# Two-layer mixture-of-experts block around attention, first layer: powers before margin gathers, end-of-turn weights and splits after its results, third expert's W2 staged apart

## The chip, the cores and the metric

One core of one Trainium2 chip. The metric is the device time of the program in microseconds; lower is better. Three runs of the kernel before gave 655.52, 657.14 and 657.23 us, median 657.14.

## What is computed

Three steps on 4096 tokens of width 256 (8 x 512), all in float32 accuracy:

```
x = x + 0.5 * moe(layernorm(x))
x = x + attn(layernorm(x))     # exp features, per token: no mixing of tokens
x = x + 0.5 * moe(layernorm(x))

moe: logits = x @ wg (8 experts); each token goes to its best expert, up to
     capacity 641 per expert, in token order; tokens over capacity give 0
     y = gelu(x @ W1[e] + b1[e]) @ W2[e] + b2[e]   (256 -> 1024 -> 256)
     out = y * softmax(logits)[e]
```

With weights w = 1 / sum(exp(logit differences to the best)), the second factor is the softmax value of the chosen expert. In the first layer it is worked out per slot from the logits' margins to the best expert (a tanh form of the exponential and a reciprocal).

## The kernel before

Everything is written by hand, one instruction stream per engine, with semaphores between them. Matmuls run in three parts: each float32 operand is split into a high part (rounded to fp32r) and the low rest, and hi*hi, hi*lo, lo*hi are accumulated (`three`, L1371 to L1373). ScalarE makes the high parts, VectorE subtracts to get the low ones.

**Routing** first (to about 31 us): TensorE makes the logits, VectorE picks the expert and the slot, and `row_idx` holds the token row of each slot. `xs[:, b, j]` are the gathered tokens of expert e (b = e % 2) in tiles j = 0 to 5 of 128 slots (the sixth, the tail, has 2). Group 0 of an expert is tiles 0 and 1, group 1 the rest.

**Expert layers**: `for ffn in range(2)`, in each a prologue for expert 0 and then turns of one expert each (`turns`, L88). A turn has x (the expert whose layer 2 runs), y (the next, whose group 0 runs ahead through layer 1) and z (the one after y). Turn 0 of the first layer is the head turn (`head`): it also prepares the attention weights. On TensorE (from L1530) a turn is: layer 1 of x group 1, blocks 0 to 3; layer 2 of x tile 0; blocks 4, 5; transposes of y group 0 (`slots_t`, L1376); layer 2 tile 1; blocks 6, 7; layer 1 of y group 0, blocks 0 to 2; layer 2 tile 2; transposes of y group 1; blocks 3 to 5; layer 2 tile 3; blocks 6, 7; and layer 2 of tiles 4 and 5 only where the expert's token count reaches them (`layer2_tail`). The output of layer 2 goes to one of two banks, so that a tile waits until the result of the tile before the last is out (`e_ro`).

What each piece is on VectorE (L1137 on), in the names of the code:

- `slots_stats(y, gi)`: mean and variance of the group's tiles (L955, L959, L962). GpSimd then raises the variance to the power -0.5 (`slots_rstd`, L496), and `slots_z` (L998) scales the rows for the transposes. `slots_lo` (L1005) makes the low part of the transposed rows.
- `slots_margins(x)` (L972) multiplies the six tiles' logit margins by the power, ScalarE takes tanh (`slots_tanh`, L640), `slots_weights` (L979 to L987) makes the weights of the results. For experts 0 and 1 the margins come by gathers of their own (`gather_margins`, L486, semaphores `e_lg`); for the others they come with the tokens.
- `hidden` (L1014): the low part of a block of the hidden layer, behind ScalarE's gelu (L607) and high part (L613). Four buffers `hbuf` lie between, so gelu of a block waits for the low part of the fourth block before it.
- `result(x, j)` (L1027, L1035): weight times layer 2 plus residual, into `ro`; `result_tail` for tiles 4 and 5, with a branch.
- `w1_lo`, `w2_lo` (L934, L940): the low parts of the weights of the coming expert.

GpSimd issues the gathers of tokens (`gather`, L478), of margins (L486) and the scatters of results (`scatter`, L509), in the order of `results(ffn)` (L519 on): after `scatter(y)` of each tile it gathers the tile of the expert after the next. SyncE issues the weight loads: W1 into `raw1`, W2 into `raw2`. In the first layer `raw2` first holds the attention weights until `p_lo`, so W2 of experts 0 and 1 goes into `w2_first`, a piece of `arena`.

The attention phase follows the first expert layer and is not touched; the second expert layer uses the same turns with ffn = 1.

## Time and profile before

| | |
|---|---|
| median of three runs | 657.14 us (655.52 to 657.23) |
| the profiled execution's own time | 656.32 us |
| its span | 654.6 us |
| TensorE busy, granted clock | 92%, 0.975 of full |
| VectorE, ScalarE, GpSimd busy | 71%, 61%, 45% |
| first expert layer, from the first to the last matmul of its turns | about 38.7 to 284 us |

The span runs from the first to the last instruction of the core. TensorE's matmuls are pipelined, so its busy share overstates how hard it works; what counts here is where it has gaps and where its clock is lower. In the rows below an engine's idle time before an instruction stands in brackets, with the instruction that ended it.

### The profile page before, as it was taken

What the parts mean: (1) busy time and instruction counts of PE and PEld (TensorE: products, weight loads), DVE (VectorE), ACT (ScalarE), POOL (GpSimd) and SP (SyncE); (2) the same over time, 40 slices, a digit from 0 to 9 for tenths busy, and PEclk for the clock granted to TensorE, in tenths of its full rate; (3) what the DMA queues carried; (4) which work ended last, traced back from release to release, by engine and by line L of the source; (5) the groups of instructions that cost most, each with busy time, mean ns of one, the idle gap of its engine ahead of it and who ended that gap; (6) DMA issues with size and microseconds to landing.
All of it is one profiled execution on the core that took longest, in us unless ns stands there. A gap on an engine that the chain in (4) does not pass through costs nothing.

```text
span 654.6 us, 14869 instructions
## 1 busy us (share of the span) xinstructions
PE 603.6 (92%) x4615; PEld 577.4 (88%) x4616; DVE 462.4 (71%) x1229; ACT 400.6 (61%) x890; POOL 292.8 (45%) x299
## 2 busy tenths in 40 slices
PE   9979699899999899988999998689999999999993
PEld 9868699889989899968998987479999999999993
DVE  3867686878778797847788877448586686676841
ACT  0147465657657667645877775277568767577740
POOL 2074845456554753342342423342445765445222
PEclk9997989999999999998999999799999999999998
DMA  8369315235153341237012122333343442433000
GB/s 322 130 231 295 111 35 173 100 110 169 50 163 109 118 139 56 83 95 253 32 60 89 50 102 99 134 121 99 104 128 104 156 150 69 165 107 104 27 19 17
DMA packets 39624, 76.54 MB, mean 117 GB/s; under 512 B 13956, under 2 KB 28428, under 8 KB 34944
## 3 DMA queue, kind: packets, MB, share of 16 engines
q1 hardware_dynamic: 30464, 59.00, 27.5%
q0 software_dynamic: 9088, 16.66, 8.1%
q8 instruction: 35, 0.57, 0.3%
q14 instruction: 37, 0.30, 0.2%
HBM read 61.20 MB, written 23.72 MB: 130 GB/s over the span
## 4 chain that ended last, share of the span: by engine, by line
PE 69%; DVE 14%; issue 7%; POOL 3%; DMA 3%; ACT 2%; DVEq 0%; ACTq 0%; POOLq 0%; SPq 0%
PE bank L1371 20%; PE bank L1372 20%; PE bank L1373 20%; PE bank L1376 4%; PE bank L1386 2%; DVE stats L955 2%; DVE lo_part L1014 1%; ACT xe L607 1%; DVE xe L998 1%; POOL xe L478 1%; PE bank L1484 1%; POOL xe L486 1%; DVE w1l L934 1%; DMA xe<-lgt,row_idx 1%; POOL xe L496 1%
## 5 line engine op out<-in xcount | busy, mean ns | idle before, releaser
L607 ACT ACTIVATE xe<-bank,b1s 128x256 f32<-128x256 f32 (+1 forms) x256 | 126.8, 495 | 96.1 <-PE bank L1373 91.6
L1371 PE MATMUL bank<-w2h,hi_part 128*128 128x256 f32 (+1 forms) x584 | 166.4, 285 | 5.6 <-DVE xe L1035 3.4
L1372 PE MATMUL bank<-w2l,hi_part 128*128 128x256 f32 (+1 forms) x584 | 165.2, 283 | 0.0
L1373 PE MATMUL bank<-w2h,lo_part 128*128 128x256 f32 (+1 forms) x584 | 164.8, 282 | 0.0
L1014 DVE TENSOR_TENSOR lo_part<-xe,hi_part 128x256 fp32r<-128x256 f32 (+1 forms) x256 | 109.4, 452 | 77.6 <-ACT hi_part L613 75.9
L1371 PE MATMUL bank<-zth,w1h 128*128 128x256 f32 (+1 forms) x512 | 154.4, 302 | 4.2 <-DVE ztl L1005 4.1
L1373 PE MATMUL bank<-zth,w1l 128*128 128x256 f32 (+1 forms) x512 | 153.4, 300 | 0.0
L1372 PE MATMUL bank<-ztl,w1h 128*128 128x256 f32 (+1 forms) x512 | 152.8, 298 | 0.0
L613 ACT CAST hi_part<-xe 128x256 fp32r<-128x256 f32 (+1 forms) x256 | 110.4, 431 | 12.0 <-ACT xe L607 1.9
L1371 PEld LDWEIGHTS bank<-w2h,hi_part 128*128 128x128 f32 (+1 forms) x584 | 109.1, 187 | 7.3 <-issue 2.8
L1373 PEld LDWEIGHTS bank<-w2h,lo_part 128*128 128x128 f32 (+1 forms) x584 | 108.8, 186 | 0.5
L1372 PEld LDWEIGHTS bank<-w2l,hi_part 128*128 128x128 f32 (+1 forms) x584 | 108.5, 186 | 0.5
L1371 PEld LDWEIGHTS bank<-zth,w1h 128*128 128x128 f32 x512 | 98.7, 193 | 5.5 <-DVE ztl L1005 3.5
L1373 PEld LDWEIGHTS bank<-zth,w1l 128*128 128x128 f32 x512 | 98.5, 192 | 0.0
L1372 PEld LDWEIGHTS bank<-ztl,w1h 128*128 128x128 f32 x512 | 98.5, 192 | 0.0
L509 POOL DMA_INDIRECT out<-xe,row_idx x48 | 51.7, 1078 | 103.4 <-DVE xe L1035 78.0
L509 POOL DMA_INDIRECT xl<-xe,row_idx x48 | 53.8, 1120 | 81.5 <-DVE xe L1035 51.9
L478 POOL DMA_INDIRECT xe<-xg,row_idx x48 | 57.6, 1201 | 19.8 <-issue 14.1
L1035 DVE SCALAR_TENSOR_TENSOR xe<-bank,xe 128x256 f32<-128x256 f32 x73 | 35.3, 483 | 32.5 <-PE bank L1373 25.2
L569 POOL TENSOR_TENSOR arena<-arena 128x256 f32<-128x256 f32 x32 | 23.4, 732 | 71.6 <-ACT arena L733 71.6
L620 ACT CAST zth<-bank 128x256 fp32r<-128x256 f32 (+1 forms) x64 | 24.1, 429 | 44.0 <-PE bank L1376 39.2
L998 DVE TENSOR_SCALAR xe<-xe 128x256 f32<-128x256 f32 x96 | 34.5, 415 | 16.5 <-issue 8.4
(181 smaller groups left out, 1098.1 us busy)
## 6 DMA issues: line engine op xcount, KB each, us to landing
raw<-w SPq DMA_DIRECT2D x30, 1024.0 KB
xe<-x_t SPq DMA_DIRECT2D x16, 256.0 KB, 4.9
xl<-x SPq DMA_DIRECT2D x4, 1024.0 KB, 8.7
out<-xe SPq DMA_DIRECT2D x8, 512.0 KB, 2.9
xe<-xl SPq DMA_DIRECT2D x7, 512.0 KB, 7.1
xg<-xe SPq DMA_DIRECT2D x3, 1072.0 KB, 5.1
xe<-b SPq DMA_DIRECT2D x16, 128.0 KB, 3.1
arena<-w SPq DMA_DIRECT2D x2, 1024.0 KB
```

Of the source, the lines that this page charges most:

```text
L478: g_.indirect_dma_start(out=xs[0:rows, b, j, 0:width], out_offset=None, in_=table, in_offset=bass.IndirectOffsetOnAxis(ap=row_idx[0:rows, ...
L509: g_.indirect_dma_start(out=(xl, out)[ffn], out_offset=bass.IndirectOffsetOnAxis(ap=row_idx[0:rows, e * ST + j:e * ST + j + 1], axis=0), i ...
L607: s_.activation(h, bank[2 + i % 4][:, 0:c1 - c0], ACT.Gelu, bias=b1s[:, x.b, f:f + 1]).then_inc(e_g, 1)
L613: s_.copy(hh[:, f, c0:c1], h).then_inc(e_hh, 1)
L620: s_.copy(zth[:, k, c0:c1], bank[k][:, 0:c1 - c0]).then_inc(e_zh, 1)
L998: v_.tensor_scalar(zs[0:rows, j - t0, :], xs[0:rows, b, j, 0:D], xs[0:rows, b, j, MEAN:MEAN + 1], xs[0:rows, b, j, RSTD:RSTD + 1], ALU.sub ...
L1014: v_.tensor_tensor(hl[:, f, c0:c1], hbuf[:, i % NH, 0:c1 - c0], hh[:, f, c0:c1].bitcast(F32), ALU.subtract).then_inc(e_hl, 1)
L1035: v_.scalar_tensor_tensor(out=ro[0:rows, p % NRO, 0:D], in0=bank[6 + p % 2][0:rows, 0:D], scalar=w, in1=xb[0:rows, p % 2, :], op0=ALU.mult ...
L1371: t_.matmul(o, ah, bh, start=first, stop=False)
L1372: t_.matmul(o, ah, bl, start=False, stop=False)
L1373: return t_.matmul(o, al, bh, start=False, stop=last)
L1376: return t_.transpose(o, a, ident[0:rows, 0:rows])
```

## The change

In the first expert layer alone (ffn = 0):

- GpSimd: the power of expert 0's group 1 stands before the six margin gathers of expert 0, not after two of them. The margin gathers of expert 1, three of which stood before the first scatter and three at the third, now stand three before the third and three before the fourth scatter. In each turn the power of y's group 1 stands before the second scatter, not before the third.
- VectorE: the statistics of expert 1's group 0 move from the head turn to the end of the prologue. In every turn the statistics of y's group 1 move ahead of `result(x, 1)` and of blocks 6 and 7 of the hidden layer. `result_tail` moves ahead of `slots_weights`, `w1_lo` and, in the head turn, the low parts of the attention weights.
- SyncE, ScalarE, VectorE: W2 of expert 2 (the third) is staged in `w2_first` too; the wait for `p_lo` moves to the load of expert 3's W2. `head` is now 1 in turn 0, 2 in turn 1 and 0 elsewhere.

```diff
--- before.py
+++ after.py
@@ -89,15 +89,15 @@
 
     def pair(i, head):
         yield Turn(ffn, i, 0), Turn(ffn, i, 1), Turn(ffn, i + 1, 0), head
-        yield Turn(ffn, i, 1), Turn(ffn, i + 1, 0), Turn(ffn, i + 1, 1), False
+        yield Turn(ffn, i, 1), Turn(ffn, i + 1, 0), Turn(ffn, i + 1, 1), 2 * head
 
     if ffn == 0:
-        yield from pair(0, True)
+        yield from pair(0, 1)
     with engine.Fori(1 - ffn, E // 2 - 1) as i:
-        yield from pair(i, False)
+        yield from pair(i, 0)
     i = E // 2 - 1
-    yield Turn(ffn, i, 0), Turn(ffn, i, 1), None, False
-    yield Turn(ffn, i, 1), Turn(ffn + 1, 0, 0), None, False
+    yield Turn(ffn, i, 0), Turn(ffn, i, 1), None, 0
+    yield Turn(ffn, i, 1), Turn(ffn + 1, 0, 0), None, 0
 
 
 def tile_at(ffn, e, p):
@@ -393,10 +393,10 @@
                         sp.dma_start(xl_rows[:, part, D:VW], lgt_rows[:, part]).then_inc(s_copy, 16)
                     weights2(Turn(0, 0, 1), w2_first)
                     weights1(Turn(0, 1, 0))
-                    sp.wait_ge(p_lo, 1)
-                    weights2(Turn(0, 1, 0))
+                    weights2(Turn(0, 1, 0), w2_first)
                     biases(Turn(0, 1, 0))
                     weights1(Turn(0, 1, 1))
+                    sp.wait_ge(p_lo, 1)
                     weights2(Turn(0, 1, 1))
                     biases(Turn(0, 1, 1))
                 else:
@@ -524,17 +524,13 @@
                         gather(0, 0, j)
                     for j in range(GA):
                         gather(0, 1, j)
+                    slots_rstd(0, 1)
                     pool.wait_ge(s_lg, 16 * PN)
-                    for j in range(GA):
-                        gather_margins(0, j)
-                    slots_rstd(0, 1)
-                    for j in range(GA, ST):
+                    for j in range(ST):
                         gather_margins(0, j)
                     slots_rstd(1, 0)
                     for j in range(GA, ST):
                         gather(0, 1, j)
-                    for j in range(ST // 2):
-                        gather_margins(1, j)
                     pool.wait_ge(s_copy, 16 * C)
                 else:
                     for e in range(EC):
@@ -546,11 +542,11 @@
                 for y in range(first, end + 2):
                     if y < end:
                         e, p = y // NY % E, y % NY
-                        if ffn == 0 and p == GA and e + 1 < E:
+                        if ffn == 0 and p == 1 and e + 1 < E:
                             slots_rstd(e + 1, 1)
-                            if e == 0:
-                                for j in range(ST // 2, ST):
-                                    gather_margins(1, j)
+                        if ffn == 0 and e == 0 and p in (2, 3):
+                            for j in range((p - 2) * ST // 2, (p - 1) * ST // 2):
+                                gather_margins(1, j)
                         if ffn == 0 and p == SURE and e + EC < E:
                             slots_rstd(e + EC, 0)
                         scatter(ffn, y)
@@ -677,11 +673,11 @@
                             w2_hi(y, k)
                         second(act, count, gelu, x, range(2, 8))
                         continue
-                    ahead = ffn == 0 and not head
+                    ahead = ffn == 0 and head != 1
                     if not last and not ahead:
                         w1_hi(y, 0)
                     second(act, count, gelu, x, range(0, 4))
-                    if head:
+                    if head == 1:
                         slots_tanh(x)
                     if not last and not ahead:
                         w1_hi(y, 1)
@@ -691,7 +687,7 @@
                         continue
                     slots_hi(y, 0)
                     staged = w2_first if head else raw2
-                    if head:
+                    if head == 1:
                         act.wait_ge(p_w, 1)
                         s_.copy(wqh[:], shifted[:, :, 0:2 * D])
                         s_.copy(wvh[:, :, 0:D], shifted[:, :, 2 * D:3 * D]).then_inc(p_hi, 1)
@@ -1137,6 +1133,7 @@
                 if ffn == 0:
                     for k in range(KD):
                         w2_lo(first, k, w2_first)
+                    slots_stats(Turn(0, 0, 1), 0)
                 dve.wait_ge(rt_used, 5 * (ffn + 1))
                 for x, y, z, head in turns(ffn, dve):
                     last = x.closing
@@ -1156,10 +1153,9 @@
                         result(x, 3)
                         result_tail(x, count, SURE)
                         continue
-                    if head:
+                    if head == 1:
                         second(dve, count, hidden, x, range(0, 2))
                         slots_margins(x, e_lg)
-                        slots_stats(y, 0)
                         second(dve, count, hidden, x, range(2, 4))
                         slots_weights(x)
                     else:
@@ -1174,7 +1170,7 @@
                         result(x, 3, ST - 1)
                         continue
                     staged = w2_first if head else raw2
-                    ahead = ffn == 0 and not head
+                    ahead = ffn == 0 and head != 1
                     slots_z(y, 0, ffn)
                     if not ahead:
                         w1_lo(y, 0)
@@ -1183,10 +1179,11 @@
                     slots_lo(y, 0)
                     if not ahead:
                         w1_lo(y, 1)
+                    if ffn == 0:
+                        slots_stats(y, 1)
                     result(x, 1)
                     second(dve, count, hidden, x, range(6, 8))
                     if ffn == 0:
-                        slots_stats(y, 1)
                         hidden(y, 0, range(0, 3))
                         slots_z(y, 1, ffn)
                     else:
@@ -1198,7 +1195,7 @@
                         slots_lo(y, 1)
                         w2_lo(y, 0, staged)
                         w2_lo(y, 1, staged)
-                        slots_margins(y, e_lg if head else None)
+                        slots_margins(y, e_lg if head == 1 else None)
                     else:
                         w2_lo(y, 1)
                         slots_lo(y, 1)
@@ -1207,12 +1204,13 @@
                     if ffn == 0 and z:
                         slots_stats(z, 0)
                     hidden(y, 0, range(6, 8))
+                    result_tail(x, count, SURE)
                     if ffn == 0:
                         slots_weights(y)
                         if z:
                             for k in range(KD):
                                 w1_lo(z, k)
-                    if head:
+                    if head == 1:
                         dve.wait_ge(p_hi, 1)
                         dve.wait_ge(p_w, 1)
                         dve.wait_ge(p_bo, 1)
@@ -1224,7 +1222,6 @@
                                 (bor[P // 2:P, :], bo_s[P // 2:P, :], bor[P // 2:P, :])):
                             q = v_.tensor_tensor(lo, full, hi.bitcast(F32), ALU.subtract)
                         q.then_inc(p_lo, 1)
-                    result_tail(x, count, SURE)
                 if ffn == 1:
                     break
```

In the order of the instructions the change shows at these two places. GpSimd, from the last gathers ahead of turn 0 to its fourth scatter (L509), before (`xl<-xe` are scatters, `xe<-xl` gathers of tokens, `xe<-lgt` gathers of margins):

```order
L486 DMA xe<-lgt,row_idx 128x8 x3
L509 DMA xl<-xe,row_idx 4096x264
L478 DMA xe<-xl,row_idx 128x264
L509 DMA xl<-xe,row_idx 4096x264
L478 DMA xe<-xl,row_idx 128x264
L496 TENSOR_TENSOR xe<-xe,half 128x4
L486 DMA xe<-lgt,row_idx 128x8 x2
L486 DMA xe<-lgt,row_idx 2x8
L509 DMA xl<-xe,row_idx 4096x264
L478 DMA xe<-xl,row_idx 128x264
L509 DMA xl<-xe,row_idx 4096x264
```

The same place now, from the first scatter on:

```order
L509 DMA xl<-xe,row_idx 4096x264
L478 DMA xe<-xl,row_idx 128x264
L496 TENSOR_TENSOR xe<-xe,half 128x4
L509 DMA xl<-xe,row_idx 4096x264
L478 DMA xe<-xl,row_idx 128x264
L486 DMA xe<-lgt,row_idx 128x8 x3
L509 DMA xl<-xe,row_idx 4096x264
L478 DMA xe<-xl,row_idx 128x264
L486 DMA xe<-lgt,row_idx 128x8 x2
L486 DMA xe<-lgt,row_idx 2x8
L509 DMA xl<-xe,row_idx 4096x264
L478 DMA xe<-xl,row_idx 128x264
```

All six margin gathers of expert 1 stand behind the second scatter; the power of its second group (`128x4`) has moved up one scatter.

VectorE at the end of turn 0: the low parts of W1 (L934), of the attention weights (L1225) and the results of tiles 4 and 5 (L1027, L1035), before:

```order
L934 TENSOR_TENSOR w1l<-raw,w1h 128x1024 x2
L1225 TENSOR_TENSOR wql<-raw,wqh 128x1024
L1225 TENSOR_TENSOR wvl<-raw,wvh 128x2x256
L1225 TENSOR_TENSOR wvl<-wgc,wvh 128x2x8
L1225 TENSOR_TENSOR wol<-arena,woh 128x2x10
L1225 TENSOR_TENSOR bor<-arena,bor 64x266
L1039 COMPARE_AND_BRANCH
L1027 SCALAR_TENSOR_TENSOR xe<-xe 128x256
L1035 SCALAR_TENSOR_TENSOR xe<-bank,xe 128x256
L1039 COMPARE_AND_BRANCH
L1027 SCALAR_TENSOR_TENSOR xe<-xe 2x256
L1035 SCALAR_TENSOR_TENSOR xe<-bank,xe 2x256
```

and now, from the result of tile 5 (L1031) on, with the weights (L975 to L983):

```order
L1031 SCALAR_TENSOR_TENSOR xe<-bank,xe 2x256
L1035 UNCONDITIONAL_BRANCH
L1039 UNCONDITIONAL_BRANCH x2
L975 TENSOR_SCALAR odds<-odds 128x48
L977 RECIPROCAL odds<-odds 128x48
L979 TENSOR_REDUCE total_w<-odds 128x6
L981 TENSOR_SCALAR total_w<-total_w 128x6
L983 RECIPROCAL xe<-total_w 128x6
L930 TENSOR_TENSOR w1l<-raw,w1h 128x1024 x2
L1223 TENSOR_TENSOR wql<-raw,wqh 128x1024
L1223 TENSOR_TENSOR wvl<-raw,wvh 128x2x256
```

The results stand before the weights, the low parts of W1 (L930) and of the attention weights (L1223), not behind them.

## Rows read from the trace of the kernel before

**Rows 1.** The page, busy time (share of the span) and instructions of each engine.
```profile
PE 603.6 (92%) x4615; PEld 577.4 (88%) x4616; DVE 462.4 (71%) x1229; ACT 400.6 (61%) x890; POOL 292.8 (45%) x299
```

**Rows 2.** TensorE's waits, 104 to 285 us: line, releaser, us in total, times, longest.
```profile
PE bank L1376 <- DVE xe L998: 4.9, 8, 1.0
PE bank L1371 <- DVE xe L1035: 2.0, 2, 1.3
PE bank L1371 <- DVEq L1048: 1.2, 1, 1.2
```

**Rows 3.** Timeline of TensorE: start, us, line, operation, [idle before <- releaser].
```profile
48.86 0.45 PE L1376 MATMUL bank<-ident,xe 128*128 128x128 f32 x1 [2.89 <-DVE xe L998]
...
63.90 0.56 PE L1376 MATMUL bank<-ident,xe 128*128 128x128 f32 x3 [0.46 <-DVE xe L998]
...
79.66 1.74 PE L1376 MATMUL bank<-ident,xe 128*128 128x128 f32 x6 [5.11 <-DVE xe L998]
...
98.97 0.36 PE L1371 MATMUL bank<-w2h,hi_part 128*128 128x256 f32 x1 [1.41 <-DVE xe L1035]
...
104.02 0.49 PE L1376 MATMUL bank<-ident,xe 128*128 128x128 f32 x3
```

**Rows 4.** Windows: busy us (count) by engine, granted clock, DMA share, GB/s.
```profile
79.00:87.00 8.00, 7.34 (x35) 6.67 (x36) 6.71 (x14) 3.65 (x9) 6.51 (x6) 0.57 0.09 27
298.00:302.00 4.00, 4.00 (x20) 3.70 (x19) 2.65 (x14) 1.80 (x5) 1.42 (x2) 0.57 1.09 355
```

**Rows 5.** Timeline of GpSimd and VectorE, 53 to 64 us.
```profile
53.69 1.00 POOL L486 DMA_INDIRECT xe<-lgt,row_idx  x1 [0.31 <-issue]
...
59.71 0.21 DVE L972 TENSOR_TENSOR odds<-xe 128x48 f32<-128x48 f32 x1 [0.80 <-DMA xe<-lgt,row_idx]
...
63.34 0.73 DVE L998 TENSOR_SCALAR xe<-xe 128x256 f32<-128x256 f32 x2
```

**Rows 6.** Timeline of VectorE, then of GpSimd, 68 to 86 us.
```profile
68.77 0.48 DVE L1027 SCALAR_TENSOR_TENSOR xe<-xe 128x256 f32<-128x256 f32 x1
...
71.24 1.40 DVE L955 BATCH_NORM_STATS2 stats<-xe 128x6 f32<-128x256 f32 x4
...
73.21 0.17 DVE L962 TENSOR_SCALAR xe<-xe 128x4 f32<-128x4 f32 x1
...
83.19 1.22 DVE L940 TENSOR_TENSOR w2l<-arena,w2h 128x1024 fp32r<-128x1024 f32 x1
...
74.06 1.23 POOL L478 DMA_INDIRECT xe<-xl,row_idx  x1 [0.30 <-issue]
...
77.94 1.06 POOL L496 TENSOR_TENSOR xe<-xe,half 128x4 f32<-128x4 f32 x1
...
83.48 1.83 POOL L509 DMA_INDIRECT xl<-xe,row_idx  x1 [0.30 <-issue]
85.62 1.30 POOL L478 DMA_INDIRECT xe<-xl,row_idx  x1 [0.30 <-issue]
```

**Rows 7.** Timeline of VectorE, 85 to 102 us.
```profile
85.46 0.20 DVE L972 TENSOR_TENSOR odds<-xe 128x48 f32<-128x48 f32 x1
...
89.13 0.48 DVE L1035 SCALAR_TENSOR_TENSOR xe<-bank,xe 128x256 f32<-128x256 f32 x1 [1.49 <-PE bank L1373]
...
91.85 0.18 DVE L979 TENSOR_SCALAR odds<-odds 128x48 f32<-128x48 f32 x1
...
95.34 1.22 DVE L1225 TENSOR_TENSOR wql<-raw,wqh 128x1024 fp32r<-128x1024 f32 x1
...
101.59 0.93 DVE L998 TENSOR_SCALAR xe<-xe 128x256 f32<-128x256 f32 x2
```

**Rows 8.** The tile lgt: time of its transfers to landing.
```profile
DMA to landing us min/median/max: 1.4/6.9/10.0
```

**Rows 9.** Timeline of VectorE at 115 and 130 us.
```profile
115.05 1.06 DVE L998 TENSOR_SCALAR xe<-xe 128x256 f32<-128x256 f32 x3 [0.33 <-issue]
...
130.46 0.76 DVE L1014 TENSOR_TENSOR lo_part<-xe,hi_part 128x256 fp32r<-128x256 f32 x2 [1.28 <-ACT hi_part L613]
```

## The prediction

> **What bounds the kernel now.** I read the page first: TensorE is busy 92% of the span, so a microsecond counts where TensorE stands still or runs at the lower clock [rows 1]. Then TensorE's waits in the first expert layer from 104 us on: 4.9 us in eight waits for VectorE's scaled rows (line 998), 2.0 us for its results (L1035) and 1.2 us for the branch behind them (L1048), 8.1 us in all [rows 2]. Then TensorE's timeline before 104 us, where turn 0 lies: 2.89 us idle before the transposes at 48.86 and 5.11 us before those at 79.66, both for line 998, and 1.41 us before layer 2 of expert 1 at 98.97 [rows 3]. Then the granted clock: a mean of 0.57 from 79 to 87 us, that is 8 x 0.43 = 3.4 us of TensorE's time gone just behind the long pause, and 4 x 0.43 = 1.7 us from 298 to 302, where pauses of the middle phase lie ahead of it [rows 4]. The levels there are 1.2 and 2.4 GHz. Last, who held line 998 back: the variance of expert 1's second group was done at 73.21 + 0.17 = 73.38, but GpSimd raised it to its power only at 77.94, since the gathers and scatters of its queue came first; VectorE had nothing to do meanwhile [rows 6].
>
> **Part 1, the powers ahead of the margin gathers (start of turn 0).** The power of expert 0's second group passes two margin gathers. At GpSimd's step of about 1.5 us (below) that is up to 3 us, less what its variance is not yet there for; it may move by 1.5 to 2.5 us, the pause before 48.86 shrinks below 1.5 us and the lower clock behind it should go. But this gain ends at a wait that the change leaves: VectorE needs all six margins of expert 0 for the weights. The last was issued at 53.69 and taken at 59.71 after 0.80 us of idleness for it, so it landed 6.0 us after its issue, with the copies in flight [rows 5]. The six now stand behind the power, so the last goes out about 0.5 us later and lands at 60.2. From the margins to the scaled rows of expert 1 VectorE took 63.34 - 59.71 = 3.6 us [rows 5]. Of it, 1.2 us are statistics of two tiles (four took 73.38 - 71.24 = 2.1 [rows 6]); they move ahead of turn 0, into a stretch where VectorE waits anyway, and I cost them there at nothing. The scaled rows start at 60.2 + 0.1 + 2.4 = 62.6 or so, the transposes at 63.1 instead of 63.90 [rows 3]. **All that the first pause gives is 0.8 us**; TensorE arrives earlier and waits some 2.5 us. If the clock falls there, it costs little, since what follows is paced by GpSimd.
>
> **Part 2, turn 0.** The second statistics pass one result and two pieces of the hidden layer, 71.24 - 68.77 = 2.5 us [rows 6]. Their variance came 73.38 - 63.34 = 10.0 us behind the start of the scaled rows, now 7.5, at 70.1. The power follows at once, the pause of 5.11 us and the 3.4 us of clock behind it go. Against it, the two hidden pieces are 2.1 us later, and TensorE waits about 1 us for the last before layer 2 of tile 2.
>
> The new cost is in GpSimd's queue. All six margin gathers of expert 1 now stand behind the second and third scatter, three and three. From 74.06 to 85.62 seven steps of that queue and one power of 1.06 us took 11.6 us, so a gather or scatter is a step of (11.6 - 1.1) / 7 = 1.5 us [rows 6]. After the power (70.1 to 71.2) nine steps pass before the last margin gather is issued: scatter, gather, three margins, scatter, gather, two margins. It goes out at 71.3 + 9 x 1.5 = 84.8. Its landing lies between 1.4 us, the shortest of these gathers [rows 8], and the 6.0 us of part 1; I take 2.6, near the low end, since the DMA share is down to 0.09 there [rows 4]: **87.4 us**. VectorE is done with the low parts of W2 by about 81 and stands still for 6 us at the margins. ScalarE's tanh and its last two hidden pieces stand behind it. TensorE has work ahead and loses 1 to 2 us there, and nearly 2 us before layer 2 of expert 1, whose bank waits for the last result.
>
> VectorE then has three pieces, one result, statistics and two pieces; before, these and their waits ran from 85.46 to 91.85, 6.4 us, of which 1.49 us were a wait for TensorE and some 0.8 other waits that are over by then [rows 7]: 4.1 us, to 91.5. What follows before the next scaled rows is the same work in another order: before, weights, low parts of W1, five attention splits, results, branch, four hidden pieces, from 91.85 to the scalings at 101.59 and 0.5 us on to their first transpose [rows 7], 10.3 us. Hence the transposes of expert 2 come at 91.5 + 10.3 = 101.8 instead of 104.02 [rows 3]. **Turn 0 with its prologue gives 2.2 us.** Layer 2 of expert 1 starts at 92.6, TensorE is through it and its two pieces 104.02 - 98.97 = 5.1 us later, at 97.7, and pauses 4 us. A pause of that size was followed by the lower clock at 79 us; I take **a loss of 2.5 us**, between 1.7 and 3.4 [rows 4]. The Trainium skill (TensorE: Matmul & The Clock Gate, HAM oscillation) says the same against this change: an array that pauses long between bursts falls to half rate each time. By it both new pauses pay; by the rows only the second has no cover.
>
> The Trainium skill (GPSIMD Engine Reference, Specifications) says that GpSimd shares its SBUF interfaces with VectorE and contends with two-input instructions. The trace agrees where a scatter of 1.83 us at 83.48 lies over two subtractions of W2 at 83.19, against 1.00 for a margin gather at 53.69 [rows 5]. By that rule GpSimd's steps behind an idle VectorE shrink toward 1.3 us (1.00 and a pause of 0.3), the last margins come 9 x 0.2 = 1.8 us sooner and the time is 1.8 us lower. The sum does without it.
>
> **Part 3, the other turns.** Results now come before weights and low parts of W1, which are 95.34 - 91.85 = 3.5 us of VectorE [rows 7], so the waits for L1035 and L1048 go (3.2 us). The statistics of the second group fill a wait of VectorE for ScalarE, so the scaled rows (115.05 in turn 1, [rows 9]) come over 1 us earlier than TensorE's waits of up to 1.0 us there. Of these 4.9 us I leave 0.7, waits of 0.2 us from one tile to the next and a rest. **Gain 8.1 - 0.7 = 7.4 us.** What covers the 3.5 us now is VectorE's wait of 1.28 us at 130.46 [rows 9] and the layer 2 of a tail tile; that is the cover to watch.
>
> **Part 4, expert 2's W2 staged apart.** Its load no longer waits for the attention splits and goes out as soon as expert 1's W2 is split. ScalarE did not wait for it before, so nothing is won; it only keeps the later splits from mattering. The next load into that buffer has more than half a turn.
>
> **Sum:** 2.2 - 2.5 + 7.4 = 7.1 us, from the profiled execution's own time of 656.3 us (span 654.6, so 1.7 us lie around it and are not touched) to 649.2, say 649. That execution is 0.8 us below the median of the three runs, 657.14.
>
> **Rivals.**
> 1. *The margins do not bind.* If GpSimd and the landings are quick, VectorE goes on at about 81 instead of 87.4, turn 0 gives 8 us instead of 2.2, and no pause brings the clock down: 656.3 - 8 - 7.4 = 641. Against it: GpSimd would have to be done six us, or four steps, sooner.
> 2. *The later turns keep their waits for scaled rows*, because something other than the statistics holds them (VectorE must still pass three hidden pieces, which may wait for ScalarE): 4.9 us stay, 649 + 4.9 = 654. Against it: at 115.05 VectorE started 0.33 us after it was free, as the power came late [rows 9].
> 3. *VectorE becomes the bound of every turn, and the kernel is slower.* At the end of each turn it waits for TensorE's tail tile with 3.5 us of work behind it, which before filled that time. If only the 1.28 us cover it, each of six turns loses 2.2 us: 649 + 13.3 = 662. It decides from a loss of 1.7 us a turn on. For it: VectorE is busy most of a turn. Against it: four of the eight experts have no tail tile, and the work before the tail keeps VectorE busy until TensorE has nearly done it.
> 4. *The change does nothing in turn 0*: the margins' waits eat its 2.2 us too and the new clock loss stays: 649 + 2.2 = 651. It lies inside the forecast's own range and has its chance there.
>
> **How the numbers follow.** Forecast 0.75, rival 1 0.08, rival 2 0.12, rival 3 0.05. The forecast's own range is 645 to 654 (a landing of 1.4 to 6.0 us moves it by -1.2 to +3.4, the clock by 0.8 to 0.9 either way, the steady gain by 1). The range of 8 in 10 takes in rival 1's edge and rival 2: 641.5 to 655. A measurement of this kernel tells 0.3%, 2 us, from no change. Faster by more: 0.73 of the forecast's 0.75, rival 1, and half of rival 2: 0.87. Within: 0.08. Slower: 0.05.
>
> **What would show it.** In the changed profile: no pause over 1.5 us near 48; a pause of 2 to 3 us before expert 1's first transposes, VectorE idle for the margins; no pause near 79; VectorE idle some 6 us for the second margins between 81 and 87; a pause of about 4 us near 101 and a clock near 0.5 behind it; from there to the end of the layer under 1.5 us of waits. Wrong would be: no wait for the second margins (rival 1), waits for line 994 (the old 998) of over 3 us after 104 (rival 2), or pauses before the first transposes of each turn (rival 3).

## The result and the profile after

The changed kernel took 649.11 us (median of four runs, 647.88 to 649.87), the kernel before 656.93 in the same session: a ratio of 0.9883, 95% interval 0.9859 to 0.9907. The prediction was 649.0 with a range of 641.5 to 655. The sum came out right; several of its terms did not, and the largest error, in the prologue, left no mark in this one number.

The page of the changed kernel, busy time by engine, answers to [rows 1]:

```profile
PE 602.3 (93%) x4615; PEld 578.8 (89%) x4616; DVE 461.3 (71%) x1229; ACT 400.3 (62%) x890; POOL 294.0 (45%) x299
```

TensorE does the same work, and the span fell from 654.6 to 648.1 us. TensorE's waits from the transposes of expert 2 to the end of the layer (100 to 278 us; line, releaser, total, times, longest) answer to [rows 2]. L994, L1010 and L1031 are the old 998, 1014 and 1035:

```profile
PE bank L1373 <- DVE xe L994: 5.8, 3, 3.5
PE bank L1368 <- DVE lo_part L1010: 1.5, 2, 0.9
```

The waits for results and for the branch are gone, and of eight waits for scaled rows three are left. One of them, of 3.54 us, stands before expert 2's first transposes, so 2.3 + 1.5 = 3.8 us lie in the later turns, against 8.1 before. TensorE's timeline answers to [rows 3]:

```profile
46.62 0.67 PE L1373 MATMUL bank<-ident,xe 128*128 128x128 f32 x4
...
63.52 0.67 PE L1373 MATMUL bank<-ident,xe 128*128 128x128 f32 x4 [4.08 <-DVE xe L994]
...
75.52 1.21 PE L1373 MATMUL bank<-ident,xe 128*128 128x128 f32 x8
...
91.89 0.36 PE L1368 MATMUL bank<-w2h,hi_part 128*128 128x256 f32 x1 [1.39 <-DVE xe L1031]
...
100.63 0.67 PE L1373 MATMUL bank<-ident,xe 128*128 128x128 f32 x4 [3.54 <-DVE xe L994]
...
186.58 0.82 PE L1373 MATMUL bank<-ident,xe 128*128 128x128 f32 x4 [1.87 <-DVE xe L994]
```

The pauses of 2.89 and 5.11 us are gone. New are 4.08 us before expert 1's first transposes, 3.54 before expert 2's, and 1.87 in a later turn. Windows (busy by engine, clock, DMA share, GB/s) show the granted clock behind these three, as [rows 4] did for the old pauses:

```profile
63.00:71.00 8.00, 7.47 (x45) 7.45 (x46) 7.74 (x22) 5.55 (x11) 2.79 (x3) 0.79 0.46 146
...
100.00:108.00 8.00, 7.37 (x44) 7.34 (x45) 6.08 (x21) 3.76 (x8) 4.19 (x4) 0.79 0.14 42
182.00:190.00 8.00, 6.12 (x39) 5.59 (x38) 5.28 (x15) 6.39 (x15) 2.85 (x3) 0.82 0.41 132
```

The timeline of GpSimd (first five rows) and VectorE (the rest) answers to [rows 5 to 7]. It holds both waits for margins:

```profile
44.81 1.15 POOL L496 TENSOR_TENSOR xe<-xe,half 128x4 f32<-128x4 f32 x1 [1.05 <-DVE xe L958]
...
54.85 0.95 POOL L486 DMA_INDIRECT xe<-lgt,row_idx  x1 [0.30 <-issue]
...
70.63 1.21 POOL L496 TENSOR_TENSOR xe<-xe,half 128x4 f32<-128x4 f32 x1 [1.24 <-DVE xe L958]
72.27 1.10 POOL L509 DMA_INDIRECT xl<-xe,row_idx  x1 [0.43 <-issue]
...
84.61 0.94 POOL L486 DMA_INDIRECT xe<-lgt,row_idx  x1 [0.30 <-issue]
...
60.64 0.21 DVE L968 TENSOR_TENSOR odds<-xe 128x48 f32<-128x48 f32 x1 [4.30 <-DMA xe<-lgt,row_idx]
...
70.37 0.17 DVE L958 TENSOR_SCALAR xe<-xe 128x4 f32<-128x4 f32 x1
...
86.76 0.21 DVE L968 TENSOR_TENSOR odds<-xe 128x48 f32<-128x48 f32 x1 [6.18 <-DMA xe<-lgt,row_idx]
...
100.08 0.73 DVE L994 TENSOR_SCALAR xe<-xe 128x256 f32<-128x256 f32 x2
```

VectorE stands 4.30 us at expert 0's margins and 6.18 us at expert 1's, and takes up the latter 2.15 us after their last gather was issued.

**Where the 6.5 us between the two profiled executions went** (656.32 and 649.84): 0.75 us is routing, which the change does not touch and which ends at 40.70 us in one and 39.95 in the other. From the first layer 1 to expert 2's transposes 63.3 us became 60.7, which gives 2.6. From there to the first transposes of the middle phase 182.85 us (104.02 to 286.87) became 179.65, which gives 3.2. The rest is equal to 0.1 us. A second profiled execution of the changed kernel (after_again below, 647.79 us) gives 0.3, 3.5 and 5.3 us for the same three, so one profile fixes each of these parts to about 2 us only.

### The profile page after: what moved, and what is told of

It is laid out like the page before. It is cut to its first block, busy times and chain, and to the rows that moved or that the text cites. A ratio compares the mean times of both kernels' runs of the same rounds, so it can differ in the third digit from the quotient of the medians.

```text
span 648.1 us, 14869 instructions
## 1 busy us (share of the span) xinstructions
PE 602.3 (93%) x4615; PEld 578.8 (89%) x4616; DVE 461.3 (71%) x1229; ACT 400.3 (62%) x890; POOL 294.0 (45%) x299
## 4 chain that ended last, share of the span: by engine, by line
PE 71%; DVE 10%; issue 7%; POOL 5%; ACT 3%; DMA 3%; DVEq 0%; POOLq 0%; ACTq 0%
PE bank L1368 21%; PE bank L1369 20%; PE bank L1370 20%; PE bank L1373 4%; PE bank L1383 2%; POOL xe L478 2%; POOL xe L486 2%; ACT xe L603 1%; DVE lo_part L1010 1%; DMA xe<-lgt,row_idx 1%; DMA xe<-xl,row_idx 1%; PE bank L1481 1%; PE bank L1444 1%; DVE stats L951 1%; POOL xl L509 1%
## 5 line engine op out<-in xcount | busy, mean ns | idle before, releaser
L1368 PE MATMUL bank<-w2h,hi_part 128*128 128x256 f32 (+1 forms) x584 | 168.3, 288 | 3.8 <-DVE lo_part L1010 1.5
L1369 PE MATMUL bank<-w2l,hi_part 128*128 128x256 f32 (+1 forms) x584 | 167.1, 286 | 0.0
L1370 PE MATMUL bank<-w2h,lo_part 128*128 128x256 f32 (+1 forms) x584 | 166.8, 286 | 0.0
L1010 DVE TENSOR_TENSOR lo_part<-xe,hi_part 128x256 fp32r<-128x256 f32 (+1 forms) x256 | 109.6, 452 | 68.2 <-ACT hi_part L609 67.0
L1368 PEld LDWEIGHTS bank<-w2h,hi_part 128*128 128x128 f32 (+1 forms) x584 | 111.3, 191 | 5.3 <-issue 3.5
L1370 PEld LDWEIGHTS bank<-w2h,lo_part 128*128 128x128 f32 (+1 forms) x584 | 110.9, 190 | 0.5
L1369 PEld LDWEIGHTS bank<-w2l,hi_part 128*128 128x128 f32 (+1 forms) x584 | 110.7, 190 | 0.5
L509 POOL DMA_INDIRECT out<-xe,row_idx x48 | 51.0, 1063 | 104.2 <-DVE xe L1031 79.2
L509 POOL DMA_INDIRECT xl<-xe,row_idx x48 | 52.7, 1097 | 82.2 <-DVE xe L1031 66.1
L1031 DVE SCALAR_TENSOR_TENSOR xe<-bank,xe 128x256 f32<-128x256 f32 x73 | 35.3, 484 | 31.0 <-PE bank L1370 23.3
L565 POOL TENSOR_TENSOR arena<-arena 128x256 f32<-128x256 f32 x32 | 23.4, 732 | 71.9 <-ACT arena L729 71.9
L478 POOL DMA_INDIRECT xe<-xl,row_idx x36 | 43.5, 1208 | 11.0 <-issue 10.1
```

The lines of the kernel that those rows point to most:

```text
L478: g_.indirect_dma_start(out=xs[0:rows, b, j, 0:width], out_offset=None, in_=table, in_offset=bass.IndirectOffsetOnAxis(ap=row_idx[0:rows, ...
L509: g_.indirect_dma_start(out=(xl, out)[ffn], out_offset=bass.IndirectOffsetOnAxis(ap=row_idx[0:rows, e * ST + j:e * ST + j + 1], axis=0), i ...
L565: g_.tensor_tensor(sq[:, t % 2, 0:D], sq[:, t % 2, 0:D], sq[:, t % 2, D:2 * D], ALU.add).then_inc(a_pair, 1)
L1010: v_.tensor_tensor(hl[:, f, c0:c1], hbuf[:, i % NH, 0:c1 - c0], hh[:, f, c0:c1].bitcast(F32), ALU.subtract).then_inc(e_hl, 1)
L1031: v_.scalar_tensor_tensor(out=ro[0:rows, p % NRO, 0:D], in0=bank[6 + p % 2][0:rows, 0:D], scalar=w, in1=xb[0:rows, p % 2, :], op0=ALU.mult ...
L1368: t_.matmul(o, ah, bh, start=first, stop=False)
```

## The experiments

Each of the twelve kernels was timed in several rounds beside the kernel before. "From layer 1" counts each profiled execution's time from the first layer 1 matmul of expert 0, so that routing drops out. The last two columns are the stretch from expert 2's transposes to the middle phase, and the pause in it that the changed kernel has at 186.58.

| kernel | median us | ratio to before (95%) | expert 1's transposes, group 0 and 1, from layer 1 | expert 2's, from layer 1 | later turns | pause |
|---|---|---|---|---|---|---|
| before | 656.42 to 657.35, by session | 1 | 23.2, 39.0 | 63.3 | 182.9 | none |
| b_tail | 655.09 | 0.9969 (0.9954 to 0.9983) | 23.9, 39.7 | 62.5 | 183.5 | 1.86 |
| b_stats | 651.07 | 0.9905 (0.9884 to 0.9926) | 24.0, 37.0 | 63.5 | 178.4 | none |
| b_both | 645.71 | 0.9828 (0.9802 to 0.9854) | 23.8, 36.8 | 58.3 | 178.3 | 1.86 |
| b_prologue | 651.39 | 0.9912 (0.9899 to 0.9926) | 24.0, 36.9 | 58.9 | 183.1 | 0.18 |
| both_stats0 | 642.96 | 0.9788 (0.9776 to 0.9801) | 22.6, 34.5 | 55.3 | 175.9 | 1.21 |
| the change | 649.11 | 0.9883 (0.9859 to 0.9907) | 23.6, 35.6 | 60.7 | 179.7 | 1.87 |
| after_again | 648.09 | 0.9873 (0.9847 to 0.9898) | 23.1, 34.9 | 59.8 | 177.6 | 1.76 |
| m0_early | 649.45 | 0.9896 (0.9861 to 0.9931) | 23.0, 35.1 | 59.9 | 180.6 | 1.86 |
| m3_early | 643.74 | 0.9799 (0.9780 to 0.9818) | 24.2, 36.2 | 56.4 | 178.0 | 1.86 |
| m3_raw2 | 644.65 | 0.9803 (0.9789 to 0.9817) | 23.3, 35.3 | 55.5 | 178.2 | 1.87 |
| a_raw2 | 647.18 | 0.9852 (0.9827 to 0.9877) | 23.4, 35.4 | 60.4 | 177.1 | 1.20 |
| a_warm | 648.43 | 0.9885 (0.9869 to 0.9902) | 23.2, 35.1 | 61.5 | 175.6 | 1.10 |
| m3_warm | 644.57 | 0.9815 (0.9792 to 0.9837) | 24.0, 36.0 | 58.6 | 175.3 | 0.76 |

### First: what binds in turn 0

**m3_early**, three of expert 1's margins ahead of the first scatter:

```diff
+                    for j in range(ST // 2):
+                        gather_margins(1, j)
                     pool.wait_ge(s_copy, 16 * C)
...
-                        if ffn == 0 and e == 0 and p in (2, 3):
-                            for j in range((p - 2) * ST // 2, (p - 1) * ST // 2):
+                        if ffn == 0 and e == 0 and p == 2:
+                            for j in range(ST // 2, ST):
```

> The changed kernel with three of expert 1's margin gathers ahead of the first scatter, in the 4.5 us in which GpSimd waits for the first result, and the other three ahead of the third scatter. Theory: in the changed kernel VectorE's 6.2 us wait for expert 1's margins (until 86.8) is what holds the end of turn 0. Then here the margins land before VectorE asks for them at about 80.6, the pause before expert 2's transposes (3.5 us, at 100.6) is under 1.5 us, they come at about 95, the clock does not fall there, and the time is 5 to 7 us under the changed kernel's 649.1: 642 to 644. Rival: VectorE's own work at the turn's end (weights, W1, attention splits) sets that place; then less than 1 us is won.

Measured 643.74. GpSimd's, VectorE's and TensorE's timelines of m3_early (one row each):

```profile
79.05 0.95 POOL L486 DMA_INDIRECT xe<-lgt,row_idx  x1 [0.30 <-issue]
```
```profile
81.79 0.26 DVE L970 TENSOR_TENSOR odds<-xe 128x48 f32<-128x48 f32 x1
```
```profile
96.89 0.67 PE L1375 MATMUL bank<-ident,xe 128*128 128x128 f32 x4 [0.24 <-DVE xe L996]
```

The last margin leaves at 79.05, VectorE takes the margins at 81.79 without waiting, and the 3.54 us pause is 0.24. The ratios differ by 5.5 us (0.9883 and 0.9799). Two kernels further down, a_raw2 and m3_raw2, differ by the place of the same gathers alone and give 3.2 us (0.9852 and 0.9803, intervals apart). It is shown that the place of these gathers costs the change between 3 and 5.5 us. GpSimd had nothing else to do where m3_early issues the first three: in the changed kernel it is idle for 4.53 us before its first scatter.

**m0_early**, expert 0's margins ahead of expert 1's first token gathers, and the first statistics back in turn 0:

```diff
-                    for j in range(GA):
-                        gather(0, 1, j)
-                    slots_rstd(0, 1)
                     pool.wait_ge(s_lg, 16 * PN)
-                    for j in range(ST):
+                    for j in range(ST - 2):
                         gather_margins(0, j)
+                    slots_rstd(0, 1)
+                    for j in range(ST - 2, ST):
+                        gather_margins(0, j)
+                    for j in range(GA):
+                        gather(0, 1, j)
```

> The changed kernel with expert 0's margin gathers ahead of expert 1's first two token gathers (four ahead of the power, two behind it), and expert 1's first statistics back in the head turn, since their tokens now land later. Theory: VectorE's 4.3 us wait until 60.6 for expert 0's margins hides what the earlier power gives. Then the margins land by about 55, expert 1's first transposes come at 60.5 to 61.5 instead of 63.5, everything of turn 0 behind them is 2 us earlier, and the time is about 647. Rival: the 4 MB of copies in flight hold whichever transfer is issued, expert 1's tokens now land late and the transposes stay at 63 or later: 649 to 650.

Measured 649.45: the theory missed, and the rival's 649 to 650 came. The margins are no longer waited for, but the power comes late again and TensorE's 2.88 us pause is back at 48.24. VectorE now waits 0.65 us for expert 1's tokens instead, as the rival said, and behind them GpSimd stands 6.38 us for expert 1's first variance. The waits were traded, and expert 1's transposes come at 23.0 from layer 1, where the change's two profiles have 23.6 and 23.1. The late second margins then end turn 0 as before (pause 3.54).

### The parts of the change one by one

**b_tail**, the kernel before with the tail's result ahead of weights and splits:

```diff
                     hidden(y, 0, range(6, 8))
+                    result_tail(x, count, SURE)
                     if ffn == 0:
                         slots_weights(y)
...
                         q.then_inc(p_lo, 1)
-                    result_tail(x, count, SURE)
```

> The kernel before with one part of the change: results of tiles 4 and 5 ahead of weights, low parts of W1 and the attention splits. Theory: TensorE's waits for results and for the branch behind them (1.4 us at 98.97, 3.2 us after 104) go, the waits for scaled rows (4.9 us after 104) and turn 0's pauses stay: 656.9 - 4 = 653. Rival: the 3.5 us of VectorE's work that now follow the results make the next transposes late instead, 0 to 1 us won: 656 to 657.

Measured 655.09, between the theory's 653 and the rival's 656 to 657. TensorE's waits, 100 to 270 us:

```profile
PE bank L1376 <- DVE xe L998: 7.5, 11, 1.9
```

The 3.2 us for results and branch of [rows 2] went, and those for scaled rows rose from 4.9 to 7.5. Most of the gain became another wait, and the later turns are no shorter (183.5 and 182.9 us): behind the new pause of 1.86 us the granted clock was 0.79 from 188 to 196 us, 8 x 0.21 = 1.7 us more.

**b_stats**, the kernel before with the second group's statistics ahead of the result, and its power ahead of the second scatter:

```diff
                         w1_lo(y, 1)
+                    if ffn == 0:
+                        slots_stats(y, 1)
                     result(x, 1)
...
-                        if ffn == 0 and p == GA and e + 1 < E:
+                        if ffn == 0 and p == 1 and e + 1 < E:
                             slots_rstd(e + 1, 1)
```

> The kernel before, with only the statistics of each turn's second group ahead of the result (as in the change) and GpSimd's power one gather earlier; the margin gathers stay where they were (three ahead of the first scatter). My theory: later turns' waits for scaled rows are the larger part of the steady gain, so about 3 us between the transposes of expert 2 and the middle phase, and in turn 0 the 5.1 us pause before expert 1's second transposes shrinks, giving 3 to 4 us more: 649 to 650. Rival (statistics earlier give nothing, TensorE then waits for the results or for ScalarE): 654 to 656.

Measured 651.07, a little above what was expected, and not by the parts that were expected. Two rows of TensorE's timeline:

```profile
76.61 0.67 PE L1377 MATMUL bank<-ident,xe 128*128 128x128 f32 x4 [0.85 <-DVE xe L998]
...
95.51 0.55 PE L1372 MATMUL bank<-w2h,hi_part 128*128 128x256 f32 x1 [3.43 <-DVE xe L1035]
```

The 5.11 us pause is 0.85, but a pause of 3.43 us for a result takes its place, and expert 2's transposes come no earlier than before (63.5 and 63.3). All of the gain is in the later turns.

**b_both**, the two edits together.

> The kernel before with the two edits of the turn's order together (tail results ahead of weights and splits; statistics ahead of the result), and nothing of the prologue, the margins or the third expert's staging. If the two edits add up and the prologue and the margin order of the change cost more than they give: 643 to 648, clearly under the changed kernel. If the margin order and the prologue of the change pay for themselves: 650 or more.

Measured 645.71. By the ratios the edits give 2.0 and 6.2 us alone and 11.3 together (of 657 us). TensorE's timeline of b_both, to be held against b_stats:

```profile
76.49 0.67 PE L1377 MATMUL bank<-ident,xe 128*128 128x128 f32 x4 [0.79 <-DVE xe L998]
...
97.99 0.67 PE L1377 MATMUL bank<-ident,xe 128*128 128x128 f32 x4 [1.06 <-DVE xe L998]
```

The 5.11 us pause is gone as in b_stats, and so is the 3.43 us pause that took its place there. The surplus lies in turn 0 alone: expert 2's transposes come 0.8 us earlier with one edit, 0.2 later with the other and 5.0 earlier with both, as each takes away the wait into which the other's gain would go. In the later turns b_both's 178.3 us are no less than the 178.4 of b_stats: beside the statistics the tail's edit gave nothing there, with a pause of 1.86 us and a clock of 0.79 behind it (180 to 188 us) that b_stats does not have.

b_both's ratio also lies below both measurements of the full change (0.9883, whose interval it does not touch, and 0.9873, whose interval overlaps by a little). Hence **the rest of the change costs time beside these two edits**, and m3_early says which part: the margins of expert 1. b_both's place for them is m3_early's.

**b_prologue**, the kernel before with the two edits of the prologue alone:

```diff
+                    slots_rstd(0, 1)
                     pool.wait_ge(s_lg, 16 * PN)
-                    for j in range(GA):
-                        gather_margins(0, j)
-                    slots_rstd(0, 1)
-                    for j in range(GA, ST):
+                    for j in range(ST):
                         gather_margins(0, j)
...
+                    slots_stats(Turn(0, 0, 1), 0)
...
                         slots_margins(x, e_lg)
-                        slots_stats(y, 0)
```

> The kernel before, with only the two edits of the prologue: expert 0's second power ahead of its margin gathers, and the statistics of expert 1's first group ahead of turn 0. By the term of my sum: 0.8 us less, 656. By what the changed kernel's trace shows (the transposes of expert 1 no earlier against the first layer 1 than before): no gain or 0.4 us of loss, 656.5 to 657.5, with a pause of about 4 us before those transposes in place of 2.9 and 0.5 us.

Measured 651.39: both expectations miss by about 5 us, though the transposes of expert 1 are no earlier, just as the second one said (24.0, a pause of 4.42 us). The gain comes one pause later. GpSimd's timeline before and in b_prologue, at expert 1's first power, and TensorE's of b_prologue:

```profile
61.28 1.02 POOL L496 TENSOR_TENSOR xe<-xe,half 128x2 f32<-128x2 f32 x1 [6.59 <-DVE xe L962]
62.47 1.10 POOL L478 DMA_INDIRECT xe<-x,row_idx  x1 [0.17 <-issue]
```
```profile
55.76 1.08 POOL L496 TENSOR_TENSOR xe<-xe,half 128x2 f32<-128x2 f32 x1
57.04 1.10 POOL L478 DMA_INDIRECT xe<-x,row_idx  x1 [0.20 <-issue]
...
74.86 1.16 POOL L496 TENSOR_TENSOR xe<-xe,half 128x4 f32<-128x4 f32 x1 [2.04 <-DVE xe L960]
```
```profile
76.68 0.67 PE L1374 MATMUL bank<-ident,xe 128*128 128x128 f32 x4 [0.74 <-DVE xe L996]
```

Before, GpSimd stands 6.59 us for expert 1's first variance, which VectorE computes only behind the margins. All of GpSimd's queue is late by that: four token gathers, three margins, two scatters with their gathers, and only then the second power at 77.94. With the statistics ahead of turn 0 that stand is gone, and the second power waits for its variance (2.04 us) instead of the variance for it. The 5.11 us pause of [rows 3] is 0.74, and no low clock follows.

**both_stats0**, b_both and of the prologue only the statistics:

```diff
+                    slots_stats(Turn(0, 0, 1), 0)
...
                         slots_margins(x, e_lg)
-                        slots_stats(y, 0)
```

> The kernel before, with the two edits of the turn's order (as in b_both) and the statistics of expert 1's first group ahead of turn 0, while the power stays between the margin gathers. If those statistics were the useful half of the prologue's edit: 1 us under b_both's ratio of 0.9828, so 0.981, 645. If the late power's pause (2.9 us) sets the end anyway: no different, 0.9828.

Measured 642.96, the lowest median of the study (ratio 0.9788; the intervals of m3_early, m3_raw2 and m3_warm overlap its own) and 2 us under the 645 that were expected. TensorE's timeline:

```profile
62.96 0.67 PE L1377 MATMUL bank<-ident,xe 128*128 128x128 f32 x4 [1.57 <-DVE xe L998]
...
95.69 0.67 PE L1377 MATMUL bank<-ident,xe 128*128 128x128 f32 x4 [1.04 <-DVE xe L998]
```

Against b_both this is 2.6 us, with intervals just apart. m3_raw2 is the same kernel with the power's move added, and its ratio of 0.9803 is no lower: beside the statistics the power's move gives nothing that can be measured. So the statistics are the useful half of the prologue's edit; the power may stay where it was. The power's move without them was not run.

### The clock

**a_warm**, twelve idle matmuls in each of turns 0 and 1, ahead of the next expert's first transposes (**m3_warm** is m3_early with the same lines):

```diff
                     second(pe, count, layer1, x, range(4, 6))
+                    if head:
+                        pe.wait_ge(e_zl, KD * 2 * y.g)
+                        warm_up(12, 0)
```

> The changed kernel with twelve idle matmuls of 512 columns in each of the two pauses of TensorE (before expert 1's and expert 2's first transposes); they write a bank that the transposes overwrite, nothing that is computed changes. Theory: the pauses of 4.1 and 3.5 us bring the clock to 1.2 GHz behind them; here the granted clock stays at 1.0 there. The first loss is covered by the wait for expert 1's margins and gives nothing, the second gives 1.5 us: 647.6. Rival a: the clock falls whatever TensorE does there: 649.1. Rival b: neither is covered, 3 us: 646.

> The changed kernel with the margins of expert 1 three ahead of the first scatter and three ahead of the third (as in m3_early), and 12 idle matmuls in the pause before expert 1's first transposes. The clock loss of 64 to 68 us (0.68 over 4 us, 1.3 us) should go: 642.5. If the idle matmuls delay the transposes as much as they give, or the clock falls later instead: 643.5 to 644, no different from m3_early.

In a_warm the clock stays at 1.00 from 60 to 108 us and both pauses shrink to 1.13 and 0.76 us, yet its ratio (0.9885) is that of the change; its median of 648.43 lies between the expected 647.6 and rival a's 649.1, though rival a's condition did not hold. The last margins, and expert 2's transposes (61.5), come no earlier, so a faster TensorE only waits there. That settles the first pause: its low clock was covered. The later turns of this profiled execution are 4.1 us shorter than the changed kernel's, but its time lies 2 us below a_warm's median; what the idle matmuls gave there is not settled. m3_warm took 644.57 where 642.5 was expected, and 643.5 to 644 if the idle matmuls got in the way: the first pause was still 1.90 us with the clock at 0.62 from 64 to 68, and in turn 1, where m3_early has no pause left, the idle matmuls stood in the way (expert 2's transposes at 58.6 from layer 1, 56.4 in m3_early).

### W2 of expert 2, and the change once more

**a_raw2**, the changed kernel with that load back in its old buffer (**m3_raw2** is the same on m3_early):

```diff
-        yield Turn(ffn, i, 1), Turn(ffn, i + 1, 0), Turn(ffn, i + 1, 1), 2 * head
+        yield Turn(ffn, i, 1), Turn(ffn, i + 1, 0), Turn(ffn, i + 1, 1), 0
...
-                    weights2(Turn(0, 1, 0), w2_first)
+                    sp.wait_ge(p_lo, 1)
+                    weights2(Turn(0, 1, 0))
```

> The changed kernel with expert 2's W2 loaded into its old buffer, behind the splits of attention, as before the change. My theory: nothing waits for that load, 649 within 1. Rival (the early load is what keeps ScalarE and VectorE going at the end of turn 0): 651 or more, with a wait for the DMA before the high parts of expert 2's W2.

> The changed kernel with the margins of expert 1 early (as in m3_early) and expert 2's W2 in its old buffer (as in a_raw2). If the separate buffer gives nothing: as m3_early, ratio 0.980, 644. If it costs what a_raw2 seemed to show (2 us): 642.

> The changed kernel itself, once more, so that the single edits are compared within one job: ratio 0.9883 as in its first measurement, 649. If the pause near 187 us is 1.9 us in one execution and 1.2 in another, it comes from ScalarE's idle time of no visible cause and not from an edit.

Measured 0.9852, 0.9803 and 0.9873. a_raw2 looks faster than the change, but its interval overlaps both measurements of the change, its median is 0.8 us outside the "649 within 1" of its expectation, and the same edit on m3_early moved 0.9799 to 0.9803. The separate buffer is worth nothing that can be measured, as predicted, and costs nothing that is shown. after_again came 1.0 us below the first measurement. Its pause was 1.76 us, so the two values that its expectation named did not appear, but its clock stayed full behind it.

## Why the prediction was right, and where it was not

**The margins of expert 1 (part 2).** The mechanism and its size were right. The last gather was predicted to leave at 84.8 and to be taken at 87.4; it left at 84.61 and was taken at 86.76. VectorE stood 6.18 us where 6 were named, the pause before expert 2's transposes was 3.54 where 4 were named, and they came at 100.63, not 101.8 (0.75 of it routing). Rival 1 fell, and m3_early shows what it would have been worth. The nine steps behind the power took 84.61 - 72.27 = 12.3 us, 1.37 each and not 1.5. While VectorE stood idle a step was 1.32 us (80.65 to 84.61). The Trainium skill (GPSIMD Engine Reference, Specifications) has GpSimd share its SBUF interfaces with VectorE and contend with instructions that read two inputs there. The trace does not decide it. Beside VectorE's subtractions of W2 (78.23 to 80.58), which read two inputs, a margin gather at 77.89 still took 1.00 us and a scatter at 79.20 took 1.15, where the scatter that the prediction named took 1.83. No run here took VectorE's work away. The 1 us charged before layer 2 of tile 2 of expert 0 was not there in the first profile; the repeated one has 1.1 us, and the later turns have two such waits (0.55 and 0.92).

**The prologue (part 1)** is the step that failed. "All that the first pause gives is 0.8 us" was a little too high for the first pause: expert 1's transposes came 0.4 us later from layer 1 than before in the first profile and 0.1 earlier in the repeated one. The last margin left 1.9 us later from layer 1, not 0.5, since the power ahead of it first waits 1.05 us for its variance, and TensorE waited 4.08 us there, not 2.5. None of this is what failed most: the prediction looked no further down GpSimd's queue than the margins. Its idle 6.59 us before 61.28 stood in the trace of before, and the edit removes them: 5.8 us alone. In the change this does not add to the sum, as the prediction had already booked the 5.11 us pause and its clock as gone, through the statistics of part 2. The pause had two cures, and each alone brings it to under 1 us (b_prologue 0.74, b_stats 0.85). So the sum stood although all the credit went to one edit where the other would have earned it too.

**The waits of the later turns (part 3)** gave less. The forecast took 7.4 us of waits, less a clock loss of 2.5 behind the last pause of turn 0, so 4.9; the stretch gained 3.2, and 5.3 in the repeated profile. Waits were 8.1 and are 3.8 (3.7 in the repeated one), a gain of 4.3 and not 7.4: 0.7 was left for what remains. This term is mis-sized in both profiles. The largest new wait is 1.87 us at 186.58, behind ScalarE. ScalarE's timeline before and after, and VectorE's after, which waits for it and then goes on to the scaled rows:

```profile
187.51 0.48 ACT L607 ACTIVATE xe<-bank,b1s 128x256 f32<-128x256 f32 x1 [4.33 <-issue]
```
```profile
182.23 0.47 ACT L603 ACTIVATE xe<-bank,b1s 128x256 f32<-128x256 f32 x1 [4.93 <-issue]
```
```profile
183.34 0.43 DVE L1010 TENSOR_TENSOR lo_part<-xe,hi_part 128x256 fp32r<-128x256 f32 x1 [1.47 <-ACT hi_part L609]
```

ScalarE stands at this place in every kernel of the study, 3.5 to 5.1 us; in b_stats and m3_warm, the two shortest, the profile puts it down to TensorE. Every kernel in which the tail's result stands early has the pause (0.76 to 1.87 us), and the three in which it stands late have none or 0.18 (before, b_stats, b_prologue). TensorE's waits for results just ahead (1.12 to 1.27 us, longest) seem to hide it in these three. Where ScalarE stood 3.9 to 4.0 us the pause was 1.1 to 1.2 (a_warm, a_raw2, both_stats0), and where it stood 4.9 to 5.1 us the pause was 1.86 or 1.87. Of the kernels with both edits of the turn's order, those with a pause of at most 1.21 us and no low clock behind it have later turns of 175.3 to 177.1 us. That is 5.8 to 7.6 below before, and near the term of 7.4, though no run took ScalarE's stand away.

**The clock.** The loss was sized at 2.5 us behind turn 0's pause. By the windows it was 8 x 0.21 = 1.7 there, 1.7 again behind the pause at 63 (named as covered, and it was), and 8 x 0.18 = 1.4 at 182, which was not foreseen. Low clock and waits overlap: TensorE's busy time from 100.6 to 280.3 rose only by 1.2 us over before's 104.0 to 286.8, and 4.3 - 1.2 = 3.1 is nearly the 3.2 found. The Trainium skill (TensorE: Matmul & The Clock Gate, HAM oscillation) ties the fall of the clock to such pauses between bursts, and the trace agrees at 4.08 and 3.54 us, but the clock fell behind the much shorter 1.87 us too; a_warm, where the clock held, shows that little was at stake up to expert 2's transposes.

**Rivals 2, 3 and 4 fell.** The many short waits for scaled rows went wherever the statistics moved (b_stats has none of them from 100 us on; the change keeps 2.3 us, behind ScalarE for the most part), no later turn ends in a wait for results, and turn 0 with its prologue gave 2.6 us and not nothing. The gaps in the terms ran both ways: turn 0 gave 0.4 us more than its 2.2, the clock took 1.3 less, the later waits gave 3.1 less, and routing, outside the change, 0.75 more. That the sum came so near is in part luck: without routing the first profiled execution is 5.7 us shorter than before's and the repeated one 8.2, where 7.1 were forecast.

## What to carry to other kernels

Follow every in-order queue to its end, not to the first operation of interest: a stand of 6.59 us on an idle-looking GpSimd delayed a power operation twelve steps later, and TensorE by 5.11 us. Where two waits alternate on one path, an edit tried alone shows less than it is worth (2.0 and 6.2 us apart, 11.3 together); judge such edits together. And a large change can win while one of its moves loses: issuing six small gathers a few queue steps later cost 3 to 5.5 us of some 13.

## What the runs showed of the hardware

- The clock can fall behind short pauses, and not each time. Windows of the repeated change show 0.57 from 48 to 56 us with no pause over 1.3 us from 40 us on, and full clock behind its pause of 1.76 us:

```profile
48.00:56.00 8.00, 7.95 (x30) 7.47 (x31) 6.11 (x14) 6.48 (x11) 6.42 (x6) 0.57 1.14 287
...
182.00:190.00 8.00, 6.24 (x52) 5.90 (x52) 6.16 (x20) 5.77 (x15) 3.21 (x4) 1.00 0.46 148
```

  The first profile of the same kernel has 0.79 from 40 to 48 and full clock from 48 to 56, and m3_raw2, with the same start and the same short pauses, has full clock in both. The two profiles of the change differ by 3.0 us to the middle phase: 0.9 up to expert 2's transposes and 2.1 behind them, where only the first has a low clock (0.82 from 182 to 190). One profiled execution is a coarse price for a clock loss.
- ScalarE stands 3.5 to 5.1 us at one place of the first layer, in most kernels waiting for nothing that the profile shows. In the changed kernel the instruction queue moved three packets between 176 and 183 us. Whether ScalarE waited for its code was not tried and stays open.
